# Attention scores with the keys on the partitions, and row maxima from a separate rounded pass

### Which function is being tuned?

```
mod = (_silu(L0_c) @ L0_wmod).reshape(L0_c.shape[0], 6, 1, -1)
...
h = _layernorm(x, axis=-1) * (1 + ca) + sa
q = x @ Wq
kv = x @ Wkv
k, v = jnp.split(kv, 2, axis=-1)
q = apply_rope(pos, q)
k = apply_rope(pos, k)
q = q * scale
sim = jnp.einsum('bhid,bjd->bhij', q, k)
sim = jnp.where(causal, neg, sim)
sim = sim - jnp.max(sim, axis=-1, keepdims=True)
attn = jax.nn.softmax(sim, axis=-1)
out = jnp.einsum('bhij,bjd->bhid', attn, v)
out = out.transpose(0, 2, 1, 3).reshape(b, n, INNER)
return out @ Wo
...
comb = jnp.sum(jax.nn.one_hot(selected, E, dtype=routing_weights.dtype) * routing_weights[..., None], axis=1)
for e in range(E):
    ye = xt @ expert_w[e].T + expert_b[e]
    out = out + ye * comb[:, e:e + 1]
```

### Which lines change?

The work between normalisation and output is rearranged. Tiles, batches, and halves of the head pairs make 32 groups; a group has one unit for each key block, 144 in all. A unit makes the scores of 128 keys (on the partitions) by 4 head pairs of 128 queries, in four matmul calls of 512 columns: two rounded ones add the negated row maximum (a column of ones times a matrix that holds the maximum of one head in each column), two exact float32 ones add the scores; in each two, one call takes row half 0 to 63 of the array (the even heads) and the other row half 64 to 127 (the odd heads). ScalarE makes the exponentials of 1024 columns of a unit, which go as they are into the product with the values. GpSimd masks the diagonal block and adds the units of a group up; the sums over keys come from a matmul with columns of ones. The row maxima come one part (tile and batch) ahead from a separate rounded pass with the queries on the partitions and a mask pass, reduced by VectorE and turned by a transpose. Queries and keys are made with the head columns on the partitions, and the rotation works on them there; sixteen DMAs for each half tile put the query halves in place. The gates of the two residuals are multiplied into the output weights and the expert weights. All stages use two PSUM tiles X0 and X1 of 1024 columns in turn, in the order of one list.

```diff
+def key_blocks(G):
+    j = tile_of(G)
+    return [j] + list(range(j))
+def product_order(G):
+    n = len(key_blocks(G))
+    return list(range(1, n)) + [0]
+def max_jobs(p):
+    width = (p // 2 + 1) * T
+    jobs = []
+    if width > BANK:
+        jobs += [(0, BANK, i, i + 1) for i in range(PAIRS)]
+    c0 = 0 if width <= BANK else BANK
+    n = BANK // (width - c0)
+    return jobs + [(c0, width, i, min(i + n, PAIRS)) for i in range(0, PAIRS, n)]
...
+            def take(stage):
+                x_, _, before = AT[stage]
+                if before:
+                    pe.wait_ge(free[x_], before)
+                return X[x_], full[x_]
+            def unit(G, i):
+                p, g, kb, u = G // 2, G % 2, key_blocks(G)[i], FIRST_UNIT[G] + i
+                j, b = divmod(p, 2)
+                if i == 0:
+                    wait_taken(pe, ("mT", p))
+                    pe.wait_ge(k_sum, j + 1)
+                    for h in range(2):
+                        pe.wait_ge(q_fed[h], 256 * (j + 1))
+                if u >= 2:
+                    pe.wait_ge(probs, u - 1)
+                to = S[u % 2]
+                for e in range(2):
+                    rows = slice(e * DH, (e + 1) * DH)
+                    nc.tensor.matmul(to[:, e * BANK:(e + 1) * BANK], ones_r[rows, :],
+                                     shift[rows, p % 2, 4 * g:4 * g + 4, :].rearrange("p n t -> p (n t)"),
+                                     start=True, stop=False)
+                for e in range(2):
+                    rows = slice(e * DH, (e + 1) * DH)
+                    last = nc.tensor.matmul(to[:, e * BANK:(e + 1) * BANK], kT[rows, b, kb * T:(kb + 1) * T],
+                                            qT[rows, j % 2, b, 4 * g:4 * g + 4, :].rearrange("p n t -> p (n t)"),
+                                            start=False, stop=True)
+                last.then_inc(scores, 1)
...
+            def pv(G):
+                p, g = G // 2, G % 2
+                j, b = divmod(p, 2)
+                to, filled = take(("pv", G))
+                order = product_order(G)
+                for at, i in enumerate(order):
+                    u, kb = FIRST_UNIT[G] + i, key_blocks(G)[i]
+                    source = P[u % RING]
+                    if len(order) == 1:
+                        pe.wait_ge(summed, SUMMED[u])
+                        source = P_sum[:, p % 2, g, :]
+                    elif i == 0:
+                        pe.wait_ge(masked, MASKED_AT[G])
+                        pe.wait_ge(probs, u + 1)
+                    for c in range(2):
+                        for e in range(2):
+                            last = nc.tensor.matmul(
+                                to[e * DH:(e + 1) * DH, c * 2 * T:(c + 1) * 2 * T], v_sb[:, b, kb, :],
+                                source[:, e * BANK + c * 2 * T:e * BANK + (c + 1) * 2 * T],
+                                start=(at == 0 and c == 0), stop=(at == len(order) - 1 and c == 1))
+                    last.then_inc(products, 1)
...
+            def scores_for_max(p, m):
+                j, b = divmod(p, 2)
+                c0, c1, i0, i1 = max_jobs(p)[m]
+                if m == 0:
+                    pe.wait_ge(q_cast, p + 1)
+                    pe.wait_ge(k_cast, j + 1)
+                    if p == 0:
+                        pe.wait_ge(masks_ready, 1)
+                to, filled = take(("max", p, m))
+                width = c1 - c0
+                last_chunk = c1 == (j + 1) * T
+                for n, i in enumerate(range(i0, i1)):
+                    for e in range(2):
+                        rows = slice(e * DH, (e + 1) * DH)
+                        at = e * BANK + n * width
+                        last = nc.tensor.matmul(to[:, at:at + width], q_r[rows, p % 2, i, :], k_r[rows, b, c0:c1],
+                                                start=True, stop=not last_chunk)
+                    if last_chunk:
+                        for half in range(2):
+                            for e in range(2):
+                                rows = slice(e * DH, (e + 1) * DH)
+                                at = e * BANK + n * width + width - T
+                                last = nc.tensor.matmul(to[:, at:at + T], ident_half[rows, half, :],
+                                                        mask_half[rows, half, :], start=False, stop=(half == 1))
+                last.then_inc(filled, 1)
...
-            def qk(j, s, b, h):
...
-                for c0, c1 in pieces:
-                    nc.tensor.matmul(S[h][:, at + c0:at + c1], qT[b][:, h, :], k_stack[:, 0, b, c0:c1],
-                                     start=True, stop=False)
-                    nc.tensor.matmul(S[h][:, at + c0:at + c1], qT[b][:, h, :], k_stack[:, 1, b, c0:c1],
-                                     start=False, stop=(c1 < width))
-                nc.tensor.matmul(S[h][:, at + width - T:at + width], ident_bf[:], mask_bf[:],
-                                 start=False, stop=True).then_inc(scores[h], 1)
...
-            def turn_probs(j, s, step, h):
...
-            def pv(j, step, b):
...
-                for k in range(nb):
-                    for h in range(2):
-                        last = nc.tensor.matmul(o_out[h * DH:(h + 1) * DH, :], v_sb[:, b, k, :],
-                                                PT[b][h][:, k * T:(k + 1) * T],
-                                                start=(k == 0), stop=(k == nb - 1))
-                last.then_inc(o_full, 1)
...
+                elif name == "q":
+                    _, t, h = stage
+                    wait_taken(pe, ("norm1T", t))
+                    if t == 0:
+                        pe.wait_ge(wq_turned, h + 1)
+                    to, filled = take(stage)
+                    rows = h1T[:, t % 2].rearrange("p b t -> p (b t)")
+                    for quad in range(2):
+                        for half in range(2):
+                            at = (quad * 2 + half) * 2 * T
+                            last = nc.tensor.matmul(to[:, at:at + 2 * T],
+                                                    wq_sb[:, 2 * h + quad, half].rearrange("p c d -> p (c d)"), rows,
+                                                    start=True, stop=True)
+                        last.then_inc(filled, 1)
...
+                elif name == "mT":
+                    p = stage[1]
+                    if len(max_jobs(p)) > PAIRS:
+                        pe.wait_ge(max_ready, p - 7)
+                    else:
+                        wait_taken(pe, ("max", p, len(max_jobs(p)) - 1))
+                    to, filled = take(stage)
+                    nc.tensor.transpose(to[:, 0:T], max_neg[:, p % 2].rearrange("p e n -> p (e n)"), ident_sb[:])\
+                        .then_inc(filled, 1)
+                elif name == "sums":
+                    p = stage[1]
+                    pe.wait_ge(summed, SUMS_BEFORE[2 * p + 2])
+                    to, filled = take(stage)
+                    for i in range(4):
+                        for c in range(4):
+                            g, e = divmod(c, 2)
+                            last = nc.tensor.matmul(to[c * 32:(c + 1) * 32, 0:T], column[:, i, :],
+                                                    P_sum[:, p % 2, g, e * BANK + i * T:e * BANK + (i + 1) * T],
+                                                    start=(i == 0), stop=(i == 3))
+                    last.then_inc(filled, 1)
...
-            def exponential(j, s, b, h, turned):
-                act.wait_ge(least_ready[h], s + 1)
-                if turned is not None:
-                    act.wait_ge(*turned)
-                width, at = blocks(j) * T, score_chunks(j)[0]
-                nc.scalar.activation(P[h][:, 0:width], S[h][:, at:at + width], ACT.Exp,
-                                     bias=least[:, h:h + 1], scale=-1.0,
-                                     accum_out=sums[b][:, h:h + 1]).then_inc(probs[h], 1)
...
+            def exponential(G, i):
+                u = FIRST_UNIT[G] + i
+                act.wait_ge(scores, u + 1)
+                if u >= RING:
+                    act.wait_ge(products, PRODUCT[u - RING])
+                    act.wait_ge(summed, SUMMED[u - RING])
...
+                nc.scalar.activation(P[u % RING][:], S[u % 2][:], ACT.Exp, scale=SCALE).then_inc(probs, 1)
...
-            def smallest(j, s, h):
-                dve.wait_ge(scores[h], s + 1)
-                width, at = blocks(j) * T, score_chunks(j)[0]
-                nc.vector.tensor_reduce(least[:, h:h + 1], S[h][:, at:at + width], AX.X, ALU.min)\
-                    .then_inc(least_ready[h], 1)
...
+            def maximum(p, m):
+                j = p // 2
+                c0, c1, i0, i1 = max_jobs(p)[m]
+                stage = ("max", p, m)
+                from_ = wait_full(dve, stage)
+                n, width = i1 - i0, c1 - c0
+                chunks = from_[:].rearrange("p (e c) -> p e c", e=2)[:, :, 0:n * width]\
```

(134 more changed lines are left out.)

1518 lines of the change are left out of this document (598 added, 920 removed).

### Where does the old version spend its time?

The page is one execution under the profiler, slowest core; times in us unless marked ns, Lnnn a source line. Parts: engine busy times, 40 slices in busy tenths (PEclk is TensorE's granted clock), DMA queues, the critical chain, the costliest instruction groups (busy, mean ns, idle before and its releaser), DMA issues.

```text
span 634.6 us, 18632 instructions
## 1 busy us (share of the span) xinstructions
PE 608.1 (96%) x5768; PEld 514.6 (81%) x5768; DVE 459.2 (72%) x1402; ACT 394.8 (62%) x1066; POOL 215.9 (34%) x528
## 2 busy tenths in 40 slices
PE   4699999999999999999999999999999999999997
PEld 3477777887787789998898888888888888888883
DVE  4668798688867886677766676866676756676667
ACT  2478588577656664667746676746676656666622
POOL 3256454545444533344332343232232210011011
PEclk9779999999999999999999999999999999999999
DMA  9312111111001100001000001000001000000000
GB/s 215 105 51 68 35 50 51 35 43 36 33 32 36 36 32 27 26 33 36 25 19 26 25 26 35 27 18 26 17 27 34 18 18 26 17 26 26 0 11 17
DMA packets 29339, 22.85 MB, mean 36 GB/s; under 512 B 7000, under 2 KB 28896, under 8 KB 29280
## 3 DMA queue, kind: packets, MB, share of 16 engines
q1 hardware_dynamic: 29136, 22.10, 11.2%
q10 hardware_dynamic: 144, 0.00, 0.0%
HBM read 4.27 MB, written 1.05 MB: 8 GB/s over the span
## 4 chain that ended last, share of the span: by engine, by line
PE 88%; DVE 7%; issue 2%; ACT 1%; DMA 1%; POOL 0%; SPq 0%; DVEq 0%; ACTq 0%
PE o_ps L478 21%; PE bankA L441 11%; PE S L423 10%; PE S L421 10%; PE bankB L441 8%; PE bankA L519 4%; PE o_ps L462 4%; PE q_ps L404 3%; PE o_ps L467 3%; PE S L425 3%; PE q_ps L408 2%; PE q_ps L405 1%; PE bankB L495 1%; DVE least L817 1%; DMA wmod_sb<-wmod_dram 1%
## 5 line engine op out<-in xcount | busy, mean ns | idle before, releaser
L817 DVE TENSOR_REDUCE least<-S 128x1 f32<-128x128 f32 (+7 forms) x256 | 192.1, 750 | 52.6 <-PE S L425 49.8
L704 ACT ACTIVATE P<-S,least 128x128 f32<-128x128 f32 (+7 forms) x256 | 190.3, 744 | 30.5 <-DVE least L817 18.6
L478 PE MATMUL o_ps<-PT,v_sb 128*64 128x128 f32 x2304 | 154.8, 279 | 0.0
L421 PE MATMUL S<-k_stack,qT 128*128 128x512 f32 (+3 forms) x384 | 152.1, 396 | 0.1
L478 PEld LDWEIGHTS o_ps<-PT,v_sb 128*64 128x64 f32 x2304 | 123.4, 137 | 15.7 <-issue 0.6
L696 ACT COPY PT<-bankA 128x512 f32<-128x512 f32 (+3 forms) x192 | 98.6, 514 | 58.9 <-PE bankA L441 58.1
L423 PE MATMUL S<-k_stack,qT 128*128 128x512 f32 (+3 forms) x384 | 129.2, 344 | 0.0
L1220 POOL TENSOR_TENSOR rope_cos<-rope_cos,rope_sin 128x128 f32<-128x128 f32 x112 | 51.8, 462 | 180.9 <-DVE rope_sin L921 180.7
L441 PE MATMUL bankA<-ident_sb,P 128*128 128x128 f32 x640 | 103.4, 276 | 2.3 <-ACT k_stack L750 1.1
L678 ACT COPY recip_cols<-q_ps 128x128 f32<-128x128 f32 x128 | 34.1, 266 | 103.0 <-PE q_ps L408 101.4
L830 DVE COPY PT<-bankB 128x256 f32<-128x256 f32 (+2 forms) x176 | 92.0, 523 | 1.9 <-PE bankB L441 1.7
(11 more groups left out here) (141 smaller groups left out, 829.9 us busy)
## 6 DMA issues: line engine op xcount, KB each, us to landing
q_feed<-q_split SPq DMA_DIRECT2D x128, 128.0 KB, 2.0
out_dram<-out_sb SPq DMA_DIRECT2D x14, 64.0 KB, 1.6
x_sb<-x_dram SPq DMA_DIRECT2D x2, 384.0 KB, 5.3
wq_sb<-wq_dram SPq DMA_DIRECT2D x1, 512.0 KB, 4.1
wo_sb<-wo_dram SPq DMA_DIRECT2D x1, 512.0 KB
we_sb<-expert_w_dram SPq DMA_DIRECT2D x1, 512.0 KB
wmod_sb<-wmod_dram SPq DMA_DIRECT2D x1, 384.0 KB, 4.0
x_sb<-x_dram SPq DMA_DIRECT2D x2, 128.0 KB, 2.6
```

Source lines behind the costliest of these rows:

```text
L421: nc.tensor.matmul(S[h][:, at + c0:at + c1], qT[b][:, h, :], k_stack[:, 0, b, c0:c1], start=True, stop=False)
L478: last = nc.tensor.matmul(o_out[h * DH:(h + 1) * DH, :], v_sb[:, b, k, :], PT[b][h][:, k * T:(k + 1) * T], start=(k == 0), stop=(k == nb - 1))
L704: nc.scalar.activation(P[h][:, 0:width], S[h][:, at:at + width], ACT.Exp, bias=least[:, h:h + 1], scale=-1.0, accum_out=sums[b][:, h:h + 1 ...
L817: nc.vector.tensor_reduce(least[:, h:h + 1], S[h][:, at:at + width], AX.X, ALU.min)\
```

### What were the times without the change?

| what | before |
|---|---|
| time, median of 3 runs (lowest to highest) | 635.47 us (634.36 to 637.77) |
| span of the profiled execution | 634.6 us |
| TensorE matmul busy | 608.1 us (96%) |
| TensorE weight load busy | 514.6 us (81%) |
| VectorE busy | 459.2 us (72%) |
| ScalarE busy | 394.8 us (62%) |
| GpSimd busy | 215.9 us (34%) |
| chain that ended last: TensorE, VectorE | 88%, 7% |
| costliest lines of the chain | products L478 21%; transposes L441 11% and 8%; scores L423 10%, L421 10% |

### Faster or slower?

Run time went up by 18.6%.

The changed kernel takes 753.85 us (median of 4 runs, 750.55 to 756.90) against 635.13 us before: a ratio of 1.186 with a 95% interval of 1.182 to 1.190. It is 119 us slower.

What follows compares the result with a forecast made beforehand. The prediction took TensorE to bound the kernel, busy 608.1 of 634.6 us before: its work afterwards, 480 us, plus 40 for start and end and 30 for bank waits. It predicted 548 us, range 498 to 605.

Steps and rivals of the forecast that it cites:

- TensorE's work after the change, 480 us: On TensorE, units, probability products, rounded scores, masks, projections, output, experts, remaining transposes and sums were together put at 480 us.
- The prices of the units: On TensorE, 0.23 us per rounded and 0.86 per exact pass; 144 units of 1.09 us, 157 us in all.
- projections, output and experts: Term of TensorE's sum for these stages, claimed to take about 100 us.
- the remaining transposes and sums: Term of TensorE's sum for transposes and sums still needed, claimed to take about 45 us.
- Row halves side by side: In the score units on TensorE, both row halves were assumed to run in parallel, 1.09 us a unit.
- The rival that was named: Row halves run one after the other; units, maxima and masks cost 200 us more, about 745 us; chance of slower 0.14.
- The other engines stay below: Engines beside TensorE: exponentials about 160 us, maxima about 175, GpSimd near 400, against TensorE's 480.
- 40 us for start and end and 30 for waits on two shared banks: Allowances added to TensorE's sum: 40 us for the span's start and end, 30 us for waits on two banks.
- GpSimd close to TensorE: GpSimd's additions and masks, up to 365 us and near 400 with the rest; level with TensorE in the last tiles.

### Why was the prediction wrong?

The forecast was 548 us, faster; the kernel took 754 us, slower. The main cause of the outcome is the serial chain that makes and places the next tile's queries, which TensorE has to wait for, directly or behind other engines' queues, once a tile. With the queries of tiles 1 to 7 left out, the kernel took 627.2 us, 127 us less than with them and just under the 635 us of the kernel before, which makes all its queries; only 28 us of the 127 is TensorE's own work. The largest link of the chain is the issue of 32 DMAs a tile on one queue, 20.5 us a tile: with 8 DMAs for the same bytes the kernel took 698.2 us, 56 us less. Of the 206 us between forecast and result some 109 are idle time of TensorE (179 us instead of the 70 that were added for it), and 96 are busy time (576 us instead of 480).

- *TensorE's work after the change, 480 us.* The prices of the units held: a unit and a rounded pair take 1.32 us from start to start as 0.23 + 0.86 + 0.23 foresaw, and the last tile, which prepares no other, fell from 100.7 to 74.9 us with TensorE busy for 72.8 of them. TensorE's busy time fell from 608 to 576 us in all. That is 96 more than 480, for two reasons of about the same size. In the trace 95 of the 576 us stand at the lower clock; if that work takes half as long at full clock, 528 us are left, an estimate. The other 48 us mean that the sum was too small by a tenth. Counting each matmul up to the start of the next and those at the lower clock by half, projections, output and experts come to an estimated 113 us (the forecast has about 100) and the remaining transposes and sums to 58 (about 45), so about half of it lies in these two round figures.
- *Row halves side by side.* Right, and no row of before could show it: the two halves of an exact score of 512 columns take 0.86 us together. The Trainium skill, page "TensorEngine Tiling (Array Packing)", section "Tiling Modes", says that different tiles can run matmuls in parallel, and the trace agrees. The rival that was named, halves one after the other at 745 us, comes near the measured 754 us by chance: its mechanism did not occur.
- *"The other engines stay below", and 40 us for start and end and 30 for waits on two shared banks.* This is the step that failed: the forecast took engines that are less busy than TensorE to cost it nothing beyond these 70 us. The other engines did stay below, at 52%, 50% and 31% busy, and TensorE was idle for 179 us all the same, where it had been idle for 27. Start and end alone took 57.0 + 42.4 = 99.4 us, where the kernel before has 52.8. TensorE also stood still for 28.0 us in all before rounded scores that needed a PSUM tile from VectorE's maxima, which stand behind the rotation of the queries in VectorE's queue; without the queries of tiles 1 to 7 that was 1.5 us. Busy sums say who could be the limit if nobody waits; they do not say what each engine's next instruction is waiting for.
- *The DMAs that place the queries* had no term at all. The account of the change names 16 of them for each half tile; their issue takes 0.60 us each on a queue that issued them one after the other, and a DMA of four times the bytes took 0.62. The kernel before also feeds its queries by DMA, 128 times at 0.49 us, and TensorE waited 5.5 us for them in all. Here the cast of the next tile's queries stands behind the units of the first group of the tile and needs all 32, and the in-order queues spread the wait: ScalarE stands before the cast of the queries, the copy of the old row sums behind it cannot pass, and TensorE waits for that copy (52.1 us in all). Moving the cast one group later, with all DMAs kept, cut that wait to 10.6 us, but the kernel only came to 728.6 us, since the maxima then stood together and TensorE waited for VectorE instead.
- *GpSimd close to TensorE.* Right in size (2.36 us an addition; in the last tile GpSimd is busy for 61.6 of 74.9 us, TensorE for 72.8), small in effect: with 8 query DMAs a tile the kernel went from 698.2 to 681.9 us when most additions covered 64 of the 1024 columns; when VectorE's maxima read 32 columns of each key range instead, it went to 674.2 us, and with both to 661.1 us.
- *The clock* was not in the sum. The mean granted clock is 0.894 instead of 0.988. Every stretch that the trace records has it at one of the two levels, 0.50 (1.2 GHz) or 1.00 (2.4 GHz), and the lower one holds for 160.5 of 755.4 us instead of 14.7 of 634.6. In the low stretch after a stop of 5.4 us a score pair took 1.91 instead of 1.02 us. TensorE was busy for 95 us at the lower level, in the kernel before for 12; if half of that is lost, an estimate, the clock itself makes some 41 of the 119 us. It comes with the stops: in the last tile, where TensorE runs through, it is 1.00.

Open is what holds the kernel without the queries of tiles 1 to 7 at 627 us, 79 above the forecast. Its start and end take 100 us, 54.7 and 45.5. The start still has the feed of tile 0 in it: 32 issues from 22.1 to 42.0 us, all on the chain of waits; with 8 DMAs a tile for all queries the start was 44.5 us instead of 57.0. The additions and maxima were shortened only in another kernel, and the round trips of the remaining side stages through the two banks were not taken away.

### What carries over to other kernels?

When a change takes work off the busiest engine, follow one piece of the next tile's data through every engine and queue before adding up busy times: the sum of that chain, set against the time in which it has to be hidden, decides whether the busiest engine gets its work. Count DMA instructions as well as bytes where one queue issues them in series. Look at what stands behind a waiting instruction in the same in-order queue, since a wait there stops results that are long ready; and if a forecast rival gives the right time, check its mechanism in the trace before believing it.

### What did the runs show of the hardware that was not expected?

- The sync engine's queue took 585 to 2036 ns to issue one of the 256 DMAs of 32 KB, 597 in the median; with 64 DMAs of 128 KB it was 621 ns, so here the number of DMAs counted and not their size. The 128 query DMAs of 128 KB in the kernel before took 486 ns each. Those of 32 KB landed 1.9 us after their issue. The DMA engines were busy for 8% of the span; the issue was the limit.
- VectorE's small instructions on two SBUF operands stood still while GpSimd added. The timeline of the changed kernel, VectorE and GpSimd (start us, us, what):

```profile
257.37 2.36 POOL L1038 TENSOR_TENSOR q_cos<-q_cos,q_sin 128x1024 f32<-128x1024 f32 x1 [5.65 <-DVE q_sin L844]
257.40 2.35 DVE L912 TENSOR_TENSOR top_w<-e_sorted,e_rec 128x4 f32<-128x4 f32 x1
...
260.93 2.34 POOL L998 TENSOR_TENSOR P_sum<-P 128x1024 f32<-128x1024 f32 x1
261.08 2.21 DVE L919 TENSOR_TENSOR comb<-comb_k 128x16 f32<-128x16 f32 x1
263.22 3.57 DVE L764 TENSOR_REDUCE max_neg<-X 128x2 f32<-128x1024 f32 x3
```

A product of 128x4 elements takes as long as the addition of 128x1024 beside it, 2.35 us; in the kernel before the same product took 0.16 us every time. The Trainium skill, page "SBUF — State Buffer", section "Who interferes with whom", says that a VectorE instruction with two SBUF inputs contends with a GpSimd instruction that reads the SBUF; the trace agrees, the wait lasting until the addition's end. With the second product (L919, 2.21 us) this costs some 4 us in VectorE's queue, in each of the five tiles in which both were held. Here the maxima (L764) come right behind, and TensorE stood still for 5.37 us until 264.49, when the first of them had freed its PSUM tile. Without the queries of tiles 1 to 7, and so without their additions on GpSimd, 7 of the 9 products at this line took 0.16 us, where here 2 of 9 do, and TensorE's rounded scores waited for the maxima for 1.5 us in all instead of 28.0; how much of that is this contention and how much the rotation's own time on VectorE was not measured apart.
